# Attention block on one core: key tiles taken in pairs, both launches and the product with V gathered into one block, and one more tile of sums on GpSimd

**Profiler page.** How to read it: one execution, slowest core, us unless ns; L and a number is a source line. 1 busy time by engine, 2 the same in 40 slices (tenths; PEclk the granted TensorE clock), 3 DMA queues, 4 the chain that set the end, 5 groups by cost and what they waited for, 6 DMA issues and landing times. The chain is left out here.

```text
span 2326.4 us, 32504 instructions
## 1 busy us (share of the span) xinstructions
PE 2179.3 (94%) x12240; PEld 733.6 (32%) x12240; DVE 1733.4 (75%) x1520; ACT 1534.5 (66%) x2613; POOL 1844.1 (79%) x557
## 2 busy tenths in 40 slices
PE   6788999999999999999999999999999999998987
PEld 3322333333333333323333333333333333232222
DVE  7767777777778777777777777777777777776644
ACT  3356676767667676766767677676767767666662
POOL 2277988979798898979879897987989798787810
PEclk8779999999999999999999999999999999999999
DMA  4101112111121211112111111211111121101101
GB/s 104 32 6 41 46 46 64 31 52 46 28 64 46 61 29 41 50 41 64 46 54 30 42 49 46 64 46 49 34 37 55 46 64 27 47 19 37 55 1 54
DMA packets 65737, 104.64 MB, mean 45 GB/s; under 512 B 23856, under 2 KB 24624, under 8 KB 65584
## 3 DMA queue, kind: packets, MB, share of 16 engines
q1 hardware_dynamic: 65584, 102.57, 15.6%
HBM read 35.14 MB, written 16.78 MB: 22 GB/s over the span
## 5 line engine op out<-in xcount | busy, mean ns | idle before, releaser
L560 ACT ACTIVATE expo<-scores_t 128x512 f32<-128x512 f32 x2048 | 1152.6, 597 | 572.2 <-PE scores_t L787 561.0
L642 DVE TENSOR_REDUCE maxima<-scores_q 128x3 f32<-128x1536 f32 (+1 forms) x688 | 1200.1, 1744 | 370.9 <-PE scores_q L787 368.4
L361 POOL TENSOR_TENSOR exp_sum<-exp_sum,expo 128x2048 f32<-128x2048 f32 x294 | 1332.6, 4533 | 47.1 <-ACT expo L560 12.8
L787 PE MATMUL scores_t<-q_stack,k_stack 97*128 97x512 f16 x2048 | 715.3, 388 | 63.3 <-ACT expo L560 53.2
L787 PE MATMUL pv<-expo,v_tok 128*32 128x512 f32 x4096 | 550.5, 610 | 0.0
L361 POOL TENSOR_TENSOR exp_sum<-expo 128x2048 f32<-128x2048 f32 x62 | 281.4, 4539 | 282.6 <-PE aux_ps L787 247.8
L787 PEld LDWEIGHTS scores_t<-q_stack,k_stack 97*128 97x128 f16 x2048 | 185.1, 96 | 740.5 <-ACT expo L560 563.8
L787 PE MATMUL scores_q<-k_hi,q_hi 32*128 32x512 f16 x2048 | 272.9, 389 | 50.0 <-DVE maxima L642 42.0
L787 PEld LDWEIGHTS scores_q<-k_hi,q_hi 32*128 32x128 f16 x2048 | 71.5, 91 | 400.7 <-issue 342.4
L787 PE MATMUL aux_ps<-pair_sum,mean_ones 128*128 128x256 f32 x512 | 145.0, 390 | 17.3 <-POOL pair_sum L347 16.6
L787 PE MATMUL aux_ps<-hidden,w2t 128*128 128x512 f32 x256 | 132.7, 605 | 4.2 <-ACT hidden L565 4.2
(11 more groups left out here) (93 smaller groups left out, 1855.7 us busy)
## 6 DMA issues: line engine op xcount, KB each, us to landing
x<-in_x_dram SPq DMA_DIRECT2D x16, 1024.0 KB, 4.9
q_stack<-q_hi SPq DMA_DIRECT2D x256, 64.0 KB, 2.0
k_stack<-k_hi SPq DMA_DIRECT2D x256, 64.0 KB, 2.0
y<-in_x_dram SPq DMA_DIRECT2D x16, 1024.0 KB, 4.8
out_dram<-y SPq DMA_DIRECT2D x32, 512.0 KB, 2.8
k_stack<-k_lo SPq DMA_DIRECT2D x128, 64.0 KB, 2.0
q_stack<-q_lo SPq DMA_DIRECT2D x128, 64.0 KB, 2.0
expo<-in_L_conv_W_dram SPq DMA_DIRECT2D x2, 256.0 KB, 3.1
```

The costliest lines, as they stand in the source:

```text
L361: add(exp_sum[:], first, expo[:, t % RING], ALU.add).then_inc(tiles_added, 1)
L560: nc.scalar.activation(expo[:, s % RING, j, :], scores_t[:, (COL_TILES * s + j) % BANKS_T, :], ACT.Exp, scale=SCALE).then_inc(exp_ready, 1)
L642: nc.vector.tensor_reduce(maxima[:, of[0]:of[-1] + 1], scores_q[:, 0:len(of), :], AX.X, ALU.max).then_inc(max_ready, 1)
L787: return nc.tensor.matmul(dst, lhs, rhs, start=start, stop=stop, skip_group_check=True)
```

**Old kernel.**

- time, median of 3 runs: 2330.19 us (2325.99 to 2330.56)
- profiled execution, its own time: 2328.34 us
- its span in the profile: 2326.4 us
- mean granted TensorE clock: 0.981 of full speed
- TensorE matmul busy: 2179.3 us (94%)
- GpSimd busy: 1844.1 us (79%)
- VectorE busy: 1733.4 us (75%)
- ScalarE busy: 1534.5 us (66%)

**Reference program.**

```python
x_tok = transpose(x.reshape(B, C, H * W), (0, 2, 1))
res = layernorm(x_tok, norm_w, norm_b)
q, k, v = (einsum('bsc,hcd->bshd', res, W) + b for W, b in ((Q_W, Q_b), (K_W, K_b), (V_W, V_b)))
attn = softmax(einsum('bshd,bthd->bhst', q, k) / sqrt(C), axis=-1)
o = einsum('bhst,bthd->bshd', attn, v)
o = einsum('bshd,hdc->bsc', o, O_W) + O_b + x_tok
m = layernorm(o, ln2_w, ln2_b)
out = gelu(m @ W1.T + b1) @ W2.T + b2 + o
```

**Patch.** The slots are taken two at a time, 16 pairs an image. In a pair TensorE issues the eight score matmuls first, with the pair's tasks cut into four gaps between them and, in 11 of the 16 pairs, one launch in the second gap (in the first image some pairs have two); then come the task `SUMu`, where the pair has one, a launch, the products with V of the two key tiles of the pair before, and a second launch. Before, every slot had its own launch and its own product with V in the midst of its four score matmuls, and 11 of the 32 slots a second launch. GpSimd adds up seven key tiles in all four units (`POOL_TILES`), so that each `SUMu` has two tiles to sum up where the second unit's had three. The product with V is no longer copied out of PSUM and then scaled: ScalarE writes the logarithm of the sum and then its inverse into `attended` in SBUF, right after one another, and VectorE multiplies `pv` by it once. ScalarE and VectorE read the tasks' products in the new order; three of the projections' high parts (before two) are VectorE's. One launch more is done ahead of the first image.

```diff
-POOL_TILES = (7, 6, 7, 7)
+POOL_TILES = (7, 7, 7, 7)
 SCHEDULE = {
-    0: ["V0"], 1: ["SUM3"], 2: ["V1"], 3: ["MEAN1_0", "MEAN1_1"], 4: ["O0"], 5: ["O1"], 6: ["O2"], 7: ["V2"],
-    8: ["O3"], 9: ["SUM0"], 10: ["VAR1_0", "MEAN2_0"], 11: ["MEAN2_1", "VAR1_1"], 12: ["V3"], 13: ["QK0", "NM1"], 14: ["QK1"],
-    15: ["QK2"], 16: ["VAR2_0"], 17: ["SUM1"], 18: ["VAR2_1"], 19: ["W1_0"], 20: ["W1_1"], 21: ["W1_2"],
-    22: ["W1_3"], 23: ["QK3", "QK4"], 24: ["QK5", "QK6"], 25: ["SUM2"], 26: ["W2_0"], 27: ["QK7"], 28: ["W2_1"],
-    29: ["NM0"], 30: ["W2_2"], 31: ["W2_3"],
+    0: ["V0", "SUM3"], 1: ["MEAN1_0", "MEAN1_1", "V1"], 2: ["O0", "O1"], 3: ["O2", "O3"], 4: ["V2", "SUM0"],
+    5: ["MEAN2_0", "MEAN2_1", "NM1", "VAR1_0"], 6: ["V3", "VAR1_1"], 7: ["QK0", "QK1"], 8: ["QK2", "SUM1"],
+    9: ["QK3", "VAR2_0"], 10: ["QK4", "VAR2_1"], 11: ["W1_0", "W1_1"], 12: ["W1_2", "W1_3", "SUM2"],
+    13: ["QK5", "QK6", "QK7"], 14: ["W2_0", "NM0", "W2_1"], 15: ["W2_2", "W2_3"],
 }
-TWO_LAUNCHES = (0, 2, 5, 7, 13, 15, 18, 21, 24, 27, 29)
+LATE = {13: ["QK6", "QK7"]}
+DVE_HI = {5, 6, 7}
+GAPS = 4
+MID_LAUNCHES = {p: 1 for p in (0, 2, 3, 4, 6, 8, 9, 10, 12, 14, 15)}
...
-            def log_of_sum(b, u):
-                sums = aux(b, f"SUM{u}")
+            def inverse_sum(b, u, n):
+                sums, recip = aux(b, f"SUM{u}"), attended[:, u // HALVES, half[u % HALVES]]
                 wait_product(act, sums)
-                nc.scalar.activation(log_sum[:], aux_ps[:, sums[0], :], ACT.Ln).then_inc(sum_logged, 1)
...
+                nc.scalar.activation(recip, aux_ps[:, sums[0], :], ACT.Ln).then_inc(aux_used[sums[0]], 1)
+                wait_used(act, sums)
+                nc.scalar.activation(recip, recip, ACT.Exp, scale=-1.0).then_inc(recip_ready, 1)
...
-            def copy_pv(n, u):
+            def divide(n, u):
                 dve.wait_ge(pv_added, SLOTS * n + KT * (u + 1))
-                nc.vector.tensor_copy(attended[:, u // HALVES, half[u % HALVES]], pv[:]).then_inc(pv_copied, 1)
...
+                part = attended[:, u // HALVES, half[u % HALVES]]
+                nc.vector.tensor_tensor(part, pv[:], part, ALU.mult).then_inc(attended_ready, 1)
...
@@ block.tensor, step @@
+                for p in range(SLOTS // 2):
+                    names = pair_tasks(b, p)
+                    launches = pair_launches(b, p)
+                    ends, mids = launches[mid_launches(b, p):], launches[:mid_launches(b, p)]
+                    open_tasks = {t: aux_parts(t, b, image_of(t, b)) for t in gap_tasks(b, p)}
+                    gaps = gaps_of(b, p) if open_tasks else [[]] * GAPS
+                    for m in range(GAPS):
+                        for j in (2 * m, 2 * m + 1):
+                            if has(b, "attend"):
+                                scores_for_exp(b, 2 * p + j // COL_TILES, j % COL_TILES)
+                        for task in gaps[m]:
+                            next(open_tasks[task], None)
+                        if m in (1, 2):
+                            for n, i in mids[m - 1:m]:
+                                scores_for_max(n, n % 2, i)
+                    for task in LATE.get(p, []):
+                        if task in names:
+                            aux_task(task, b, image_of(task, b))
+                    for task in names:
+                        if task.startswith("SUM"):
+                            aux_task(task, b, image_of(task, b))
+                    for n, i in ends[:1]:
+                        scores_for_max(n, n % 2, i)
+                    late_times_v(b, par, 2 * p - 2)
+                    late_times_v(b, par, 2 * p - 1)
+                    for n, i in ends[1:]:
+                        scores_for_max(n, n % 2, i)
...
@@ block.vector, step @@
+                for p in range(SLOTS // 2):
+                    launches = pair_launches(b, p)
+                    ends, mids = launches[mid_launches(b, p):], launches[:mid_launches(b, p)]
...
+                    for n, i in mids:
+                        take_max(n, i)
...
+                    for n, i in ends[:1]:
                         take_max(n, i)
+                    for task in scalar_first + late[-1:]:
                         read_aux(task, b, par)
+                    if p in NORMALISE and has(b, LAYERNORM_PART[NORMALISE[p][0]]):
+                        normalise(b, *NORMALISE[p])
+                    for n, i in ends[1:]:
+                        take_max(n, i)
+                    u = (2 * p // KT - 1) % UNITS
+                    if 2 * p % KT == 0 and has(b, "attend" if p else "tail"):
+                        divide(b if p else b - 1, u)
```

More of the change, by code:

```diff
@@ L35 @@
 AUX = 2
-PV_LAG = 2
 EXP_TABLES = "natural_log_exp_and_others"
-POOL_TILES = (7, 6, 7, 7)
+POOL_TILES = (7, 7, 7, 7)
 SCHEDULE = {
[5 rows of a table removed]
-}
-TWO_LAUNCHES = (0, 2, 5, 7, 13, 15, 18, 21, 24, 27, 29)
-FIRST_TWO_LAUNCHES = (0, 2, 4, 5, 6, 7, 8, 10, 13, 15, 18, 21, 24, 27, 29)
-AFTER_EXP = {11: ["z_hi0"], 13: ["z_hi1"], 5: ["square1_0"], 6: ["square1_1"], 12: ["square2_0"], 14: ["square2_1"]}
-READ_AFTER = {"VAR1_0": 2, "QK5": 2, "QK6": 3}
[4 rows of a table added]
+}
+LATE = {13: ["QK6", "QK7"]}
+DVE_HI = {5, 6, 7}
+GAPS = 4
+MID_LAUNCHES = {p: 1 for p in (0, 2, 3, 4, 6, 8, 9, 10, 12, 14, 15)}
+FIRST_MID_LAUNCHES = {**MID_LAUNCHES, 0: 2, 1: 2, 2: 2, 3: 2, 4: 2}
+AFTER_FOURTH = {6: ["z_hi0"], 7: ["z_hi1"]}
+AFTER_EIGHTH = {2: ["square1_0"], 3: ["square1_1"], 5: ["square2_0"], 7: ["square2_1"]}
 PAIR_SUMS = {0: [("mean", 1, 0), ("mean", 1, 1)],
              8: [("square", 1, 0), ("square", 1, 1), ("mean", 2, 0), ("mean", 2, 1)],
[L56 to L62, removed]
+             13: [("square", 2, 0)], 16: [("square", 2, 1)]}
+NORMALISE = {5: (1, 0), 6: (1, 1), 9: (2, 0), 10: (2, 1)}
+Z_LO = {12: 0, 14: 1}
+GELU = {13}
+JOINS = {5: 1, 14: 0}
 LAYERNORM_PART = {1: "ln1", 2: "mlp"}
@@ L97, in build @@
     LAUNCHES_0 = -(-A_UNITS // (GROUPS * BANKS_Q))
-    AHEAD = LAUNCHES_0 + 3 + len([t for t in TWO_LAUNCHES if t >= 29])
+    AHEAD = LAUNCHES_0 + 7
+    OPENING_LAUNCHES = LAUNCHES_0 + 1
     STACK = 3 * D
@@ L136, in in_prologue, with pair_tasks, gap_tasks, gaps_of @@
         return isinstance(b, int) and b < 0
-    def slot_tasks(b, s):
-        return [t for t in SCHEDULE.get(s, []) if has(b, part_of(t))]
+    def pair_tasks(b, p):
+        return [t for t in SCHEDULE.get(p, []) if has(b, part_of(t))]
     def tasks(b):
[L143 to L149, removed]
+        return [t for p in range(SLOTS // 2) for t in pair_tasks(b, p)]
+    def gap_tasks(b, p):
+        return [t for t in pair_tasks(b, p) if not t.startswith("SUM") and t not in LATE.get(p, [])]
+    def gaps_of(b, p):
+        parts = [t for t in gap_tasks(b, p) for _ in range(1 if t.startswith("NM") else 2)]
+        return [[t for m, t in enumerate(parts) if m * GAPS // len(parts) == gap] for gap in range(GAPS)]
+    def mid_launches(b, p):
+        return (FIRST_MID_LAUNCHES if is_first(b) else MID_LAUNCHES).get(p, 0)
+    def pair_launches(b, p):
+        first = (OPENING_LAUNCHES if is_first(b) else LAUNCHES * b + AHEAD) + sum(2 + mid_launches(b, q) for q in range(p))
+        mine = [divmod(first + i, LAUNCHES) for i in range(2 + mid_launches(b, p))]
         return [(n, i) for n, i in mine if n < B]
     FULL = len(tasks(1))
-    assert SLOTS + len(TWO_LAUNCHES) == LAUNCHES
-    assert [slot_launches(b, s)[0] for b in (0, 1) for s in (13, 29)] == [(1, 0), (1, LAUNCHES_0), (2, 0), (2, LAUNCHES_0)]
-    assert slot_launches(1, 0) == [(1, AHEAD), (1, AHEAD + 1)]
+    assert SLOTS + sum(MID_LAUNCHES.values()) == LAUNCHES
+    assert pair_launches(1, 0)[0] == (1, AHEAD) and pair_launches(0, 4)[-1] == (0, LAUNCHES - 1)
+    assert pair_launches(1, 4)[-1] == (1, LAUNCHES - 1) and pair_launches(1, 13)[0] == (2, LAUNCHES_0 - 1)
     def aux_before(b):
@@ L217, in build @@
         attended = sb("attended", [P, GROUPS, T])
-        log_sum = sb("log_sum", [P, HALF])
         maxima = sb("maxima", [P, A_UNITS])
@@ L249, in build @@
         aux_used = [sem(f"aux_used{i}") for i in range(AUX)]
-        pv_copied = sem("pv_copied")
-        sum_logged = sem("sum_logged")
+        attended_ready = sem("attended_ready")
         mean_summed = sem("mean_summed")
@@ L569, in read_aux @@
                 if task.startswith("SUM"):
-                    log_of_sum(b, int(task[3:]))
+                    inverse_sum(b, int(task[3:]), b - 1 if task == "SUM3" else b)
                 elif task.startswith("VAR"):
@@ L575, in read_aux @@
                 elif task.startswith("QK") and int(task[2:]) not in DVE_HI:
-                    if int(task[2:]) - 1 in DVE_HI:
-                        wait_used(act, aux(b, f"QK{int(task[2:]) - 1}"))
                     qk_hi(b + 2, par, int(task[2:]), aux(b, task))
@@ L587, in step @@
             def step(b, par):
-                for s in range(SLOTS):
-                    names = slot_tasks(b, s)
-                    for j in range(COL_TILES):
```

(84 more changed lines are left out.)

**Effect.** Change in run time: +3.7%.

The kernel after takes 2414.95 us (median of 4 runs, 2414.01 to 2416.84) against 2328.55 us before (median of 4): a ratio of 1.0373, 95% interval [1.0355, 1.0391], so it is 86 us slower. Between images in the middle of the run the time per image rises from 136.7 to 142.4 us (mean of twelve images, from one image's first exponential to the next one's).

A forecast was written before the change was run, and what follows sets the result against it. The prediction took TensorE, 94% busy, as the bound: 3.6 and 0.89 us an image saved, 72 us in all, other terms about cancelling, so 2330 - 72, about 2255 us, 8 times in 10 between 2205 and 2325.

The forecast's parts named there:

- 36 fewer changes of array shape save 3.6 us an image: On TensorE: 126 changes of shape an image become 90, at an estimated 0.1 us each, removing 3.6 us.
- The tile of sums that GpSimd takes over saves another 0.89 us an image: In the second unit: the tile of sums given to GpSimd takes 0.89 us an image off TensorE's path.
- GpSimd's chain costs about 2 us an image at the second unit: TensorE will wait for the second unit's last addition on GpSimd, by estimate 2 us an image.
- the additional addition just fits at the old pace: GpSimd's extra addition of 4.55 us an image fits into the next unit's wait of 4.72 us for TensorE.
- Eight score matmuls in a row wait less often for exponentials than four cut apart, which offsets the rest: On TensorE: fewer waits for ScalarE's exponentials, taken to about cancel GpSimd's cost and the waits in pairs with little work.
- VectorE is off the path: Dropping the copy of the product with V frees VectorE, which does not set the time; no gain counted.
- It ends on the other side if GpSimd's waits stay, at 2403 us: Rival: first additions keep idling 15.4 us each, extra 4.55 us an image add 73 us, 2403 us; slower given 0.14.
- the 4.5 that were forecast: TensorE's saving in us an image from fewer shape changes and the tile of sums, 72 us in all.

**Why the prediction was wrong.**

The measured outcome, 86 us slower, has one main cause: **the block of launch, V, launch makes TensorE wait for VectorE.** The second launch needs the three PSUM banks of the first, and VectorE frees them only with its reduction of 1.755 us. From launch to launch VectorE needs 0.44 us until it begins, the 1.755, and 0.14 until TensorE goes on: 2.34 us. TensorE has 0.32 for the launch and 1.86 for V in between, so it waits 0.16 us in every pair, and 0.33 more in five pairs where VectorE first reads a product: 16 x 0.165 + 5 x 0.33 = 4.3 us an image. With reductions of half the width in both kernels (half of the keys are left out of the maxima), the distance between them fell from 86 us to 34.5. With VectorE's list alone reordered in the five pairs the kernel after gained 23 us, 1.6 an image, as worked out.

The Trainium skill, VectorE: DVE Perf Modes, section "Why PSUM operands drop a tier", caps 32-bit operands in PSUM at one element a cycle; with the 0.96 GHz of its section "Specifications" that is 0.80 us for 768 elements, an estimate from that page. The trace agrees: 1536 elements took 1.755 us and 768 took 0.955, 0.80 less.

The second cause is GpSimd's order: the projection of the ninth pair waited 1.7 us for the second half of `z_lo` (the low part of the layernorm's output, which GpSimd makes), and in 7 of the ten images between 500 and 2000 us the clock fell to its lower level after that. Taking this one subtraction (with a pair sum) earlier in GpSimd's list gave 35 us, 2.2 an image, both measured with six tiles in the second unit. The two causes were not taken away together.

Point by point, the prediction of 2255 us:

- *36 fewer changes of array shape save 3.6 us an image.* This held roughly. The trace too has 36 fewer; summed over the distances from start to start, with at most 0.105 us a change, they cost some 12.4 us an image before and 9.4 after. The joined V takes 1.86 us when nothing waits, against 2 x 1.00 before. The Trainium skill, TensorEngine Tiling (Array Packing), section "Key Properties", says that a change of tiling mode drains the engine. The trace agrees in that a change costs time, about 0.1 us each.
- *The tile of sums that GpSimd takes over saves another 0.89 us an image.* TensorE's work did fall by that, but as a gain it depends on the order of the rest. In the kernel after, giving the tile back to TensorE cost 11 us. In the kernel before, handing it to GpSimd and changing nothing else cost 53 us: TensorE waited 2.9 us an image for GpSimd's last addition and then ran slower for some microseconds.
- *GpSimd's chain costs about 2 us an image at the second unit.* The place was right, the wait was not: not the sums waited but the projection in front of them, whose `z_lo` stands in the same list. And it cost more than the wait, since the clock went down after it. That the additional addition just fits at the old pace was a misreading. In the kernel before, GpSimd waits 4.72 us from 1269.62 us on, ahead of the third unit's first addition, but the product of the sums, which it waits for, starts 1.8 us into that wait (TensorE's timeline):

```profile
1271.38 1.06 PE L787 MATMUL aux_ps<-exp_sum,sum_ones 128*32 128x512 f32 x8
```

  The rest is the product itself, so an addition of 4.5 us delays it by 2.8, near the 2.9 us that TensorE waited when the tile alone was handed over.
- *Eight score matmuls in a row wait less often for exponentials than four cut apart, which offsets the rest.* This step failed, with its sign. In the kernel before 13 score matmuls an image wait for the exponential that frees their bank (they start 0.055 us behind its end) and lose 4.2 us; in the kernel after 36 do and lose 6.5. Two score matmuls need two banks; where the work in the gap is short (0.65 us for a part of a projection), the next two take 0.69 to 0.72 us instead of 0.44, and at times the first of them has waited too, as on TensorE in the kernel after:

```profile
1310.74 0.38 PE L799 MATMUL aux_ps<-z_lo,wk_hi 128*128 128x512 f16 x1
1311.51 0.88 PE L799 MATMUL scores_t<-q_stack,k_stack 97*128 97x512 f16 x2 [0.39 <-ACT expo L566]
1312.22 0.38 PE L799 MATMUL aux_ps<-z_hi,wk_hi 128*128 128x512 f16 x1
```

- *VectorE is off the path.* This is the step that decided. It was read off its share of 75% and off the copy of V's product that it loses. The prediction counted the launches' changes of shape and did not lay the 1.755 us of a reduction beside the 1.86 us of TensorE's work between two launches. Even before, TensorE lost 1.8 us an image in front of launches, and with halved reductions next to nothing; in the kernel after it lost 5.2.
- *It ends on the other side if GpSimd's waits stay, at 2403 us.* The time came close, but by another road, so that is luck. The waits did nearly stay (14.0 us an image before the first additions, against 15.4), yet they did not set the pace: with GpSimd's seventh tile removed the kernel became 11 us slower still.

Between images in the middle of the run, TensorE's own steps and changes of shape fell from 129.2 to 124.7 us, the 4.5 that were forecast. Its waits, read from the same distances from start to start, grew from 7.4 to 17.6: in front of launches from 1.8 to 5.2, in front of score matmuls from 4.3 to 7.5, in the projection that needs the second `z_lo` from 0.1 to 2.3, and elsewhere from 1.2 to 2.7, mostly a wait of 1.1 us for VectorE at the layernorm products of the sixth pair. That makes 10.2 lost and 4.5 saved, the 5.7 by which an image became longer. The waits for reductions and for `z_lo` were each taken away by a run; no run took away those for exponentials or at the layernorm products, and what these are worth by themselves stays open.

**What to carry to other kernels.**

When two uses of one buffer are brought close together on the busiest engine, lay the full loop of that buffer (start of the producer to start of the consumer, the consumer's time, the way back) beside the work that is left between them; a consumer that is idle a quarter of the span can still be the one that sets the pace there. A coarser order also moves the moments at which the other engines' lists are needed, so go through each list for the item that is needed first and stands behind a long one. Work handed to an engine with room on average is only free where that engine has room at that place.

**What the runs showed of the hardware.**

A wait of TensorE can cost more than its length. In the kernel after, after 1.68 us of waiting for `z_lo`, the granted clock was 0.50 (1.2 GHz) in a stretch that followed, where it had been 1.00. It did not always end so: in three of the ten images between 500 and 2000 us the same wait left the clock at 1.00, and the projection's steps took their usual 0.22 us. In the kernel before with seven tiles, after 2.93 us of waiting, eight sum instructions took 1.11 us instead of 0.89, at a mean granted clock of 0.66, and in all ten images between 500 and 2000 us the clock was lower behind that wait.
